# Half of the old-state products ahead of the block products in a gated graph network kernel

### Which function is being tuned?

```python
# x: (16, 512, 256): 16 graphs of 512 nodes with 256 features; adj: (512, 512)
for _ in range(3):
    a = einsum('nm,bmd->bnd', adj, h)           # in_mat and out_mat are both adj
    av = concatenate([a, a], axis=-1)
    z  = sigmoid(av @ w3.T + b3 + h @ u3.T + c3)
    r  = sigmoid(av @ w4.T + b4 + h @ u3.T + c3)
    hv = tanh(av @ w5.T + b5 + (r * h) @ u5.T + c5)
    h  = (1 - z) * h + z * hv
out = layernorm(x + h)
```

### What was edited?

`state_products` takes the output halves that it is to compute. In a unit with block products those of the first output half are issued ahead of the block products, together with the waits for the old state, and those of the second half behind them. The first two units still run both halves at once.

```diff
                     pe.wait_ge(adj_sums_rest_ready, 2)
 
+                pe.wait_ge(ht_head_ready, 2 * u + 2)
+                pe.wait_ge(ht_rest_ready, 2 * u + 2)
+
+                pe.wait_ge(r_ready, 2 * u)
+                state_products(parity, rows_out=(0,))
+
                 block_product(u, chain, A11, H11, 1)
                 block_product(u, pair_sum, S1, T1, 2)
...
                 pe.wait_ge(snap_ready, snaps_before(u) + 4)
                 block_product(u, chain, A22, T4, joins=True)
-
-                pe.wait_ge(ht_head_ready, 2 * u + 2)
-                pe.wait_ge(ht_rest_ready, 2 * u + 2)
-
-                pe.wait_ge(r_ready, 2 * u)
-                state_products(parity)
-
-            def state_products(parity, setup=False):
-
-                for n in range(12):
+                state_products(parity, rows_out=(1,))
+
+            def state_products(parity, setup=False, rows_out=(0, 1)):
+
+                for n in range(6 * rows_out[0], 6 * rows_out[-1] + 6):
                     o, k, part = n // 6, n // 3 % K, n % 3
```

### What does the profiler show before the change?

The page is one execution under the profiler, slowest core; times in us unless marked ns, Lnnn a source line. Parts: engine busy times, 40 slices in busy tenths (PEclk is TensorE's granted clock), DMA queues, the critical chain, the costliest instruction groups (busy, mean ns, idle before and its releaser), DMA issues.

```text
span 913.6 us, 15391 instructions
## 1 busy us (share of the span) xinstructions
PE 905.0 (99%) x4915; PEld 788.4 (86%) x4915; DVE 777.7 (85%) x1592; ACT 541.7 (59%) x1042; POOL 28.1 (3%) x40
## 2 busy tenths in 40 slices
PE   8999999999999999999999999999999999999997
PEld 7888888888888888888888888888888888888886
DVE  7988689887898888988889788888888888888887
ACT  5565566656665566656665566656655666556654
POOL 0000000000000000000000000000000000000001
PEclk9999999999999999999999999999999999999999
DMA  6222212322123211331213312233122421221213
GB/s 230 93 93 79 61 47 93 112 96 70 46 92 126 81 69 46 115 118 66 69 48 126 125 46 70 69 119 111 46 74 78 138 78 46 92 70 47 70 52 110
DMA packets 78251, 77.98 MB, mean 85 GB/s; under 512 B 8592, under 2 KB 56720, under 8 KB 78224
## 3 DMA queue, kind: packets, MB, share of 16 engines
q1 hardware_dynamic: 78224, 77.63, 25.5%
HBM read 44.57 MB, written 33.03 MB: 85 GB/s over the span
## 4 chain that ended last, share of the span: by engine, by line
PE 98%; DMA 1%; DVE 0%; ACT 0%; POOL 0%; issue 0%; ACTq 0%; SPq 0%; POOLq 0%
PE ps_r L486 14%; PE ps_v L392 9%; PE ps_v L393 9%; PE ps_v L394 9%; PE ps_r L392 9%; PE ps_r L393 9%; PE ps_r L394 9%; PE ps_agg L439 7%; PE ps_agg L446 7%; PE ps_agg L441 7%; PE ps_agg L398 1%; PE ps_x L446 1%; PE ps_x L441 1%; PE ps_x L439 1%; PE ps_r L498 1%; DMA x_all<-in_adj_t 1%
## 5 line engine op out<-in xcount | busy, mean ns | idle before, releaser
L735 ACT ACTIVATE z<-ps_r,bias 128x512 f32<-128x512 f32 x96 | 66.3, 690 | 148.6 <-PE ps_r L394 148.4
L392 PE MATMUL ps_r<-a_head,w_head 128*128 128x512 f32 x376 | 146.3, 389 | 0.0
L393 PE MATMUL ps_r<-a_rest,w_head 128*128 128x512 f32 x376 | 146.3, 389 | 0.0
L394 PE MATMUL ps_r<-a_head,w_rest 128*128 128x512 f32 x376 | 146.3, 389 | 0.0
L439 PE MATMUL ps_agg<-adj_head,hn_head 128*128 128x256 f32 x552 | 144.8, 285 | 0.0
L441 PE MATMUL ps_agg<-adj_rest,hn_head 128*128 128x256 f32 x552 | 143.4, 282 | 0.0
L446 PE MATMUL ps_agg<-adj_head,hn_rest 128*128 128x256 f32 x552 | 111.0, 283 | 0.0
L441 PEld LDWEIGHTS ps_agg<-adj_rest,hn_head 128*128 128x128 f32 x552 | 105.0, 190 | 1.8
L439 PEld LDWEIGHTS ps_agg<-adj_head,hn_head 128*128 128x128 f32 x552 | 104.1, 189 | 1.8
L684 ACT COPY rh<-ps_agg 128x256 f32<-128x256 f32 x184 | 68.7, 373 | 52.5 <-PE ps_agg L446 49.9
L791 ACT ACTIVATE r<-ps_r,bias 128x512 f32<-128x512 f32 x96 | 66.2, 690 | 40.1 <-PE ps_r L394 39.6
(11 more groups left out here) (143 smaller groups left out, 1941.8 us busy)
## 6 DMA issues: line engine op xcount, KB each, us to landing
bounce<-v SPq DMA_DIRECT2D x94, 256.0 KB, 2.0
hn<-bounce SPq DMA_DIRECT2D x256, 64.0 KB, 2.0
x_all<-in_x SPq DMA_DIRECT2D x16, 512.0 KB, 3.3
xt<-in_x_t SPq DMA_DIRECT2D x16, 512.0 KB, 4.3
hn_ended<-bounce SPq DMA_DIRECT2D x120, 64.0 KB, 2.0
out<-x_all SPq DMA_DIRECT2D x15, 512.0 KB, 2.7
x_all<-in_w_t SPq DMA_DIRECT2D x3, 512.0 KB, 8.3
x_all<-in_adj_t SPq DMA_DIRECT2D x4, 256.0 KB, 5.7
```

Of the source, the lines that this page charges most:

```text
L392: nc.tensor.matmul(acc, lhs_head, rhs_head, start=first, stop=False, skip_group_check=joins)
L393: nc.tensor.matmul(acc, lhs_head, rhs_rest, start=False, stop=False, skip_group_check=joins)
L394: return nc.tensor.matmul(acc, lhs_rest, rhs_head, start=False, stop=last, skip_group_check=joins)
L735: nc.scalar.activation(z[:, o, :], ps_r[:, o, :], ACT.Sigmoid, bias=bias[:, 0, o:o + 1]).then_inc(z_ready, 1)
```

### How long did it take before?

| what | before |
|---|---|
| median of 3 runs | 915.41 us (915.12 to 915.45) |
| profiled execution: its time, its span | 915.55 us, 913.6 us |
| PE busy | 905.0 us (99%), 4915 matmuls |
| DVE busy | 777.7 us (85%) |
| ACT busy | 541.7 us (59%) |
| share of PE in the chain that ended last | 98% |
| L486 (`state_products`), three rows of 192 matmuls, busy | 75.1, 75.1, 74.9 us |
| granted clock, mean | 0.998 |

### What happened to the run time?

The kernel now needs 1.3% more time.

| | before | after |
|---|---|---|
| median | 915.26 us (914.94 to 915.45) | 926.84 us (926.05 to 927.92) |
| span of the profiled execution | 913.6 us | 924.3 us |
| DVE busy / ACT busy | 777.7 / 541.7 us | 787.4 / 533.7 us |

The ratio is 1.0128, 95% interval 1.0116 to 1.0141: 11.6 us slower, or 0.252 us in each of the 46 units with block products.

The account below looks back on a forecast made before the run. The prediction took TensorE to bound the kernel; a late gate (0.15 us) and its second input (up to 0.1) were taken as 0.2 us in each of 46 units, 9.2 us, giving 924.0 us, range 918.5 to 929.0.

Parts of the forecast that it names:

- TensorE's stream is closed: Steady unit: TensorE, busy 905.0 of 913.6 us, runs products without a gap; moving six can only keep that or open one.
- The chain of copies: Behind the last block product: first rest at about +0.60, second from +0.94 to +1.35, fourth ends at +2.04.
- VectorE's three sums: VectorE, ahead of the rests: sums depend on products ending sooner relative to the hand-over, so rests wait for the head alone.
- the late gate: Update gate's start: wanted at +1.37, predicted at about +1.5, 0.15 us late.
- its second input: Update gate, wanted 0.68 us after the gate's start: about ready in time, may add up to 0.1 us.
- VectorE's slide: VectorE's work behind the rests: slides by about 1 us, which its idle time holds.
- The way to no slowdown: Second rest lands just in time if the copy chain is 0.2 us shorter: 915.4 us; within 0.2% chance 0.12.

### Why was the prediction right?

Times with a plus sign are counted in us from the hand-over, the start of the first product behind the last block product. A rest is VectorE's subtraction that makes half a tile of `a_rest`.

**What bounds the kernel.** The prediction said that TensorE's stream is closed, so that a move of products can only keep it or open a gap. That held: the same 4915 matmuls ran, and the time rose by 11.6 us, from 915.26 to 926.84 us, inside the predicted 918.5 to 929.0 (924.0 was named). A gap opened.

**The main cause.** In each of 46 units the update gate's first product waits for VectorE's second subtraction, which makes the rest of the aggregation. It ends at +1.36 and lets the gate's weights be loaded at +1.48. Before, twelve products of 0.23 us covered this chain of copies; now six do, and an unbroken stream wants the load at +1.15. Three measurements show it. With the change kept and the gate's products reordered, so that the two that need only the head run first, the kernel took 915.23 us: all of the loss gone. With three products behind the block products instead of six it took 957.6 us, with seven 917.68 us. And the load stood at +1.48 with seven, six and three products behind alike, in all 46 units.

**The chain of copies.** The prediction put the first rest at +0.60, the second from +0.94 to +1.35 and the end of the fourth at +2.04. The trace after has +0.60, +0.95 to +1.36, and about +2.03. That VectorE's three sums would no longer delay the rests was right too: the last sum starts at 524.58, 0.09 us ahead of the hand-over, where it started 0.62 us behind it before. The reason given for it was wrong. The prediction said that the sums depend on products that end sooner; but the last copy that the first sum needs ends 0.88 us ahead of the hand-over in the kernel before (515.98 + 0.37, hand-over 517.23) and 0.87 us ahead in the kernel after (523.43 + 0.37, hand-over 524.67). Before, VectorE itself was late: it was still transposing the state of the unit before. That ended 0.06 us behind the hand-over; with six products ahead of the block products it ended 1.28 us ahead of it (523.39). Had the rests kept their old place (the second ended at +1.70), the gap would have been larger. The first three rows are of the kernel before, the last two of the kernel after.

```profile
515.98 0.37 ACT L684 COPY rh<-ps_agg 128x256 f32<-128x256 f32 x1 [0.56 <-PE ps_agg L446]
516.58 0.71 DVE L1032 STREAM_TRANSPOSE v<-ht 128x512 f32<-128x512 f32 x1
517.22 0.38 DVE L865 TENSOR_TENSOR r<-rh 128x256 f32<-128x256 f32 x1
```

```profile
523.43 0.37 ACT L685 COPY rh<-ps_agg 128x256 f32<-128x256 f32 x1 [0.55 <-PE ps_agg L446]
523.91 0.42 DVE L866 TENSOR_TENSOR r<-rh 128x256 f32<-128x256 f32 x1 [0.51 <-ACT rh L685]
```

**The term that was missing.** The prediction took 0.15 us for the late gate and up to 0.1 for its second input, and settled on 0.2 us a unit; 0.25 was measured by the medians, 0.23 in the traces. The opening was sized well: predicted at about +1.5, it came at +1.51, of which 0.12 us lie between the end of the second rest and the load and 0.03 between the load and the product. By the stream of the kernel before that is 0.12 us late. What was not itemised is the first product after a late load: 0.30 us instead of 0.23, 0.08 more. The products after it, the second input's among them, added about 0.03, where up to 0.1 was allowed. The two terms that the prediction had were each a little too large (0.15 for 0.12, and 0.05 for 0.03), and that made up for part of the missing one.

**VectorE's slide.** The prediction said that VectorE's later work slides by about 1 us and fits into its idle time. In one of the units that have little of it, where VectorE also makes statistics for the layer norm, its multiplication of the reset gate with the state waited 0.94 us for ScalarE before and 0.27 us after. The first row is of the kernel before, the second of the kernel after.

```profile
487.65 0.69 DVE L1076 TENSOR_TENSOR rh<-r,xt 128x512 f32<-128x512 f32 x1 [0.94 <-ACT r L791]
```

```profile
493.48 0.69 DVE L1077 TENSOR_TENSOR rh<-r,xt 128x512 f32<-128x512 f32 x1 [0.27 <-ACT r L792]
```

It still waits for ScalarE there, so VectorE isn't the late one. The run with the reordered gate, which kept the slide and lost no time (915.23 us), shows that the slide was free on the whole; but the room is nearly used up, as in its trace the same multiplication starts 0.04 us after VectorE's operation before it. In a few other units, near the start and the end of the kernel, VectorE goes into that multiplication without a wait in the kernel before already.

**The way to no slowdown.** The prediction's counter-case was a chain 0.2 us shorter, with the time staying at 915.4 us. By the rows measured it would not quite have been enough: the load would still have come at +1.28 for a wanted +1.15. With seven products behind the block products, where the load is 0.10 us late, the kernel lost 0.05 us a unit; so this case, an estimate from that run, would have cost at least 2.3 us.

### What carries over to other kernels?

Products that don't depend on the result in flight are worth their place behind the last product of a chain, as cover for the copies that follow it. Before moving some away, add up that chain (here 1.48 us to the next weight load) and count how much cover stays (1.15 us for six products): most of the difference is paid in every repetition (a load 0.10, 0.33 and 1.02 us late cost 0.05, 0.25 and 0.92 us a unit), and with more cover than that the gate opens on time, as it did with nine products behind. Where cover is short, let the operations that need only the early part of the result go first and wait for the late part just before its use: here the first wait for a rest moved from +1.15 to +1.60, 0.45 us of room without a further instruction of work, and the whole 11.6 us came back.

### What did the runs show of the hardware?

The waits view of the kernel after names ScalarE's head copies (46 waits, 16.6 us), but with the gate's products reordered, so that its first load waits for heads alone, that load came on time (+1.15) and the kernel took 915.23 us. The wait was for two semaphores; the rests of VectorE were the late ones. A named releaser of a double wait is to be checked against the program text.

A weight load that comes 0.10 us late isn't free: with seven products behind the block products 0.05 us a unit were lost. In a closed stream the load starts with the product before it, about 0.22 us ahead of its own (loads at 519.84 and 520.07, their products at 520.06 and 520.29, in the kernel with the reordered gate). The Trainium skill, TensorE: Matmul & The Clock Gate, section Step-by-step: what each phase is for, says that TensorE pulls weight loads ahead of running matmuls, so that the next weights load while a product runs; these rows agree. Once the stream had stopped, the next product started 0.03 us after its load began and took 0.30 us to the next start, both with six and with three products behind the block products.
